# First cross attention: scores by head pairs in 64-row halves, one-row masks, a normalisation moved to ScalarE, weight sums and weight rounding placed elsewhere

## The chip, the cores and the metric

One Trainium2 chip, all eight of its cores (two dies of four). Each core has five engines that run their own instruction queues strictly in order and meet only at semaphores: TensorE (PE in the profile, with PEld for its weight loads), VectorE (DVE), ScalarE (ACT), GpSimd (POOL) and SyncE (SP, which here only issues transfers). The metric is the device time in microseconds of the slowest core, as the median of several runs.

## What is computed

Two decoder layers over `x` of shape (2, 2048, 512), with a context of 77 rows. This document is about the second block of the first layer, a cross attention of 16 heads of 32 columns, and about what is prepared inside it for the block behind it, a feed-forward block whose weights are rounded to -1, 0 or 1 and whose activations are rounded to integers.

```python
x = x + L0_attn(layernorm(x))            # attention 1
# cross attention: Q from the normalised x, K and V from the context
Q, K, V = heads(layernorm(x) @ Wq), heads(ctx @ Wk), heads(ctx @ Wv)   # 16 heads of 32
scores = einsum('bhqd,bhkd->bhqk', Q, K) / sqrt(32)
scores = where(mask == 0 or k > q, -inf, scores)     # k < 77, q < 2048
x = x + concat(softmax(scores) @ V) @ Wo
# feed-forward block
wq = clip(round(w / mean(|w|)), -1, 1)               # of w1 and of w2
xq = round(u * 127 / max|u|), u = rmsnorm(layernorm(x))
h = gelu(xq @ wq1 + b1);  x = x + (quantised h) @ wq2 + b2
```

Since there are 77 keys, the causal mask differs from row to row only in the first 128 rows; behind them every row has the same mask.

## The kernel before

Each core works on the 2048 rows of one batch element as 16 tiles of 128 rows, and keeps `x` in SBUF. The first blocks are `l0_attention` (tiles named a_), `l0_cross_attention` (x_) and `l0_ffn` (f_); a barrier of all engines stands between blocks. Inside a block every engine runs its own software pipeline: `run_stages` takes a list of (lag, stage) and in iteration i calls, in the list's order, stage(i - lag) for each. So the lists set the order on each engine by hand, and nothing reorders it. "Iteration" below is this i; tile t's stage of lag n runs in iteration t + n.

In the cross attention, one tile goes this way (lines are those of the profile):

- GpSimd multiplies what attention 1 left (`move`, L465); VectorE adds it to `x` and takes mean and variance (`statistics`, L496 to L503, lag 0); GpSimd makes 1/sqrt(var + eps) in two one-column operations (`layernorm_scale`, L471 and L473); VectorE writes the normalised tile (`normalise`, L509).
- TensorE transposes it (`turn_xn`, L696, lag 1); ScalarE and VectorE split it into a high and a low bf16 half (`high_xn` L652, `low_xn` L516).
- TensorE makes the queries, already transposed, with 48 matmuls (`queries`, L717, lag 2); ScalarE copies them out (`keep_qT`, L632).
- Scores (`score`, L732 and L733, lag 2): four banks of four heads. For each bank one matmul with the identity lays down the mask (128x308, bf16), and one f32 matmul of 128 rows, counted as two instructions, adds the product with a block-diagonal `keys` in which three quarters are zero. `score([0, 1])` and `score([2, 3])` share two banks, so the second pair waits for the exponentials of the first.
- VectorE takes each row's maximum (`tops`, L525); ScalarE makes 16 exponentials with their sums (`exponentials`, L643); VectorE divides (`divide`, L534 and L536).
- TensorE transposes the probabilities (`turn`, L744, lag 3), ScalarE copies them out in four pieces (`keep_pT`, L663, first pieces 0 and 1, later 2 and 3), TensorE multiplies with the values (`mix_first`, `mix_last`, L757).
- ScalarE and VectorE split the result (`high_a` L670, `low_a` L545), TensorE projects it (`out_projection`, L707, 12 matmuls, lag 4), VectorE adds it to `x` (`residual`, L551).

For the next block the same block also does this:

- ScalarE sums |w| over the eight chunks of the two feed-forward weights (`weight_sums`, L678, two in each of iterations 0 to 3); TensorE, VectorE make the means (iterations 4 and 5).
- VectorE scales and clips each chunk (`round_weights`, L572 and L574, iterations 7 to 14), GpSimd writes it as bf16 (`integers_of_weights`, L481).
- For the first eight tiles (EARLY), beginning AHEAD = 10 iterations behind, VectorE takes the statistics of the finished rows (L579, L587), GpSimd their roots (`two_norms`, six chained one-column operations, L397), VectorE normalises them (`new_normalise`, L593), finds the peak and scales (`peak`, `quantise`, L599 to L617), and ScalarE writes integers (`integers`, L684).

ScalarE's list before is keep_qT, high_xn, keep_pT of pieces 0 and 1, exponentials 0 and 1, integers, keep_pT of pieces 2 and 3, exponentials 2 and 3, high_a, weight_sums. TensorE's is queries, turn_xn, turn_first, score([0, 1]), out_projection, mix_first, score([2, 3]), mix_last.

## Time and profile before

| | |
|---|---|
| time, median of 3 runs | 1111.88 us (1111.04 to 1112.77) |
| profiled execution, its own time | 1109.29 us |
| its span, slowest core (of 1100.5 to 1107.5) | 1107.5 us |
| mean granted TensorE clock of that core | 0.955 |
| cross attention within the span | from about 167.7 to 401.5 us |
| TensorE busy over the span | 976.1 us (88%) |
| VectorE, ScalarE, GpSimd busy | 760.2 (69%), 649.0 (59%), 364.7 us (33%) |

The page of the profile gives busy time over the whole program, so it doesn't say which engine a stage waits for. For that, the timeline of one engine shows every instruction with its start, its duration and, in brackets, how long the engine sat idle before it and who ended that wait. TensorE's instructions overlap, so what one costs is read from the distance between starts. The granted clock is 1.00 at 2.4 GHz and 0.50 at 1.2 GHz.

### The profile page before, as it was taken

What the parts mean: (1) busy time and instruction counts of PE and PEld (TensorE: products, weight loads), DVE (VectorE), ACT (ScalarE), POOL (GpSimd) and SP (SyncE); (2) the same over time, 40 slices, a digit from 0 to 9 for tenths busy, and PEclk for the clock granted to TensorE, in tenths of its full rate; (3) what the DMA queues carried; (4) which work ended last, traced back from release to release, by engine and by line L of the source; (5) the groups of instructions that cost most, each with busy time, mean ns of one, the idle gap of its engine ahead of it and who ended that gap; (6) DMA issues with size and microseconds to landing.
All of it is one profiled execution on the core that took longest, in us unless ns stands there. A gap on an engine that the chain in (4) does not pass through costs nothing. (4 is left out here: it accounts for less than half of the span.)

```text
span 1107.5 us, 25000 instructions; the slowest of 8 cores (1100.5 to 1107.5 us)
## 1 busy us (share of the span) xinstructions
PE 976.1 (88%) x9707; PEld 656.5 (59%) x9707; DVE 760.2 (69%) x1565; ACT 649.0 (59%) x1422; POOL 364.7 (33%) x635
## 2 busy tenths in 40 slices
PE   3999985899988957988868999999999985999996
PEld 1454434666655623444437868777778764577885
DVE  4435425679999736798936888888888883556553
ACT  3334327877656727997956666766656632327663
POOL 2433432113334306688741022232232132342000
PEclk9999997999999978998998999999999996899999
DMA  8500900000000032000001000010000000614550
GB/s 263 161 2 4 301 0 1 1 2 2 1 2 2 2 112 89 1 1 1 1 17 68 2 2 3 2 40 3 2 2 3 2 2 5 212 39 145 187 167 36
DMA packets 13454, 52.24 MB, mean 47 GB/s; under 512 B 2635, under 2 KB 2891, under 8 KB 10008
## 3 DMA queue, kind: packets, MB, share of 16 engines
q1 hardware_dynamic: 12904, 47.49, 13.2%
q10 hardware_dynamic: 432, 3.15, 1.0%
q8 instruction: 78, 1.28, 0.5%
q14 instruction: 40, 0.33, 0.1%
HBM read 49.58 MB, written 1.05 MB: 46 GB/s over the span
## 5 line engine op out<-in xcount | busy, mean ns | idle before, releaser
L643 ACT ACTIVATE x_probs<-x_banks,x_ntop 128x77 f32<-128x77 f32 x256 | 79.2, 336 | 21.3 <-DVE x_ntop L525 21.3
L1115 PE MATMUL f_banks<-store_store,f_qhT 128*128 128x512 bf16 x256 | 59.5, 387 | 2.3 <-DVE all_x L1026 1.5
L1105 PE MATMUL f_banks<-store_first,f_qxT 128*128 128x512 bf16 x128 | 41.4, 407 | 22.6 <-ACT f_qxT L1041 22.6
L2255 DVE TENSOR_TENSOR store_store<-store_store 128x1024 bf16<-128x1024 f32 x30 | 37.2, 1240 | 27.9 <-ACT store_store L2333 27.8
L643 ACT ACTIVATION_READ_ACCUMULATOR x_probs<-x_banks,x_ntop 128x1 f32 x256 | 55.3, 216 | 0.0
L990 DVE SCALAR_TENSOR_TENSOR f_hid<-f_banks,store_scale,f_b 128x512 f32<-128x512 f32 x64 | 45.4, 746 | 13.3 <-DMA f_b<-in_b_f 8.5
L1850 PE MATMUL a_banks<-a_xh,store_wh 128*128 128x128 bf16 x512 | 50.5, 222 | 3.2 <-ACT a_v L1684 1.8
L2585 PE MATMUL l_banks<-all_x,store_store 128*128 128x256 bf16 x384 | 48.4, 277 | 4.2 <-DVE all_x L2311 3.2
L1850 PE MATMUL a_banks<-a_xl,store_wh 128*128 128x128 bf16 x512 | 50.2, 221 | 0.0
L1850 PE MATMUL a_banks<-a_xh,store_wl 128*128 128x128 bf16 x512 | 50.2, 221 | 0.0
L346 PE MATMUL a_banks<-a_wh,a_xh 128*128 128x512 bf16 x192 | 50.2, 384 | 0.0
L346 PE MATMUL a_banks<-a_wh,a_xl 128*128 128x512 bf16 x192 | 50.2, 384 | 0.0
L346 PE MATMUL a_banks<-a_wl,a_xh 128*128 128x512 bf16 x192 | 50.0, 383 | 0.0
L997 DVE TENSOR_REDUCE f_ah<-f_hid 128x1 f32<-128x2048 f32 x16 | 36.6, 2285 | 16.1 <-ACT f_hid L1053 15.8
L663 ACT COPY x_pT<-x_banks 77x512 f32<-77x512 f32 x64 | 35.0, 586 | 20.4 <-PE x_banks L744 20.4
L471 POOL TENSOR_TENSOR x_var_eps<-x_mv,all_eps 128x1 f32<-128x1 f32 x16 | 3.1, 191 | 132.6 <-DVE x_mv L503 132.6
L1115 PEld LDWEIGHTS f_banks<-store_store,f_qhT 128*128 128x128 bf16 x256 | 25.3, 99 | 33.6 <-issue 3.2
L235 DVE TENSOR_SCALAR l_q_hat<-a_banks,a_rnorm 128x512 f32<-128x512 f32 x16 | 12.0, 750 | 48.2 <-POOL a_rnorm L206 48.2
L1053 ACT ACTIVATE f_hid<-f_hid 128x2048 f32<-128x2048 f32 x16 | 30.6, 1910 | 23.0 <-DVE f_hid L990 23.0
L733 PE MATMUL x_banks<-l_keys,x_qT 128*128 128x308 f32 x128 | 43.9, 430 | 0.0
L2585 PEld LDWEIGHTS l_banks<-all_x,store_store 128*128 128x128 bf16 x384 | 37.7, 99 | 10.2 <-DVE all_x L2311 4.0
L744 PE MATMUL x_banks<-all_ident,x_probs 128*77 128x128 f32 x256 | 38.3, 282 | 4.6 <-DVE x_probs L536 4.6
(416 smaller groups left out, 2927.3 us busy)
## 6 DMA issues: line engine op xcount, KB each, us to landing
store_store<-in_w_f SPq DMA_DIRECT2D x32, 512.0 KB, 4.2
store_store<-in_w_f SPq DMA_DIRECT2D x8, 1024.0 KB, 17.4
all_x<-in_x SPq DMA_DIRECT2D x16, 256.0 KB, 3.2
store_store<-in_w_x SPq DMA_DIRECT2D x4, 1024.0 KB, 9.0
store_store<-in_w_a ACTq DMA_DIRECT2D x3, 1024.0 KB, 12.2
store_store<-in_w_x0q SPq DMA_DIRECT2D x1, 1024.0 KB, 8.2
store_store<-in_w_x0k SPq DMA_DIRECT2D x1, 1024.0 KB, 11.2
store_store<-in_w_x0v SPq DMA_DIRECT2D x1, 1024.0 KB, 12.9
```

Source lines behind the costliest of these rows:

```text
L346: mm = nc.tensor.matmul(bank, s[:, p, c, :], half[:, j, c, :], start=n + c == 0, stop=n == 2 and c == DC - 1)
L643: e = nc.scalar.activation(probs[:, p, h], psS(j)[:, n], ACT.Exp, bias=ntop[:, p, h:h + 1], accum_out=total[:, p, h:h + 1])
L663: nc.scalar.copy(pT[:, g % 2].rearrange("k n t -> k (n t)"), psP(g)).then_inc(pT_ready, 1)
L733: nc.tensor.matmul(psS(j), qT[:, p, j, :], x0.keys[:, j].rearrange("p (n k) -> p n k", n=HC), start=False, stop=True).then_inc(scores, 1)
L744: mm = nc.tensor.transpose(psP(g)[:, n * P:(n + 1) * P], probs[:, p, g * HC + n, :], ident[:])
L990: nc.vector.scalar_tensor_tensor(out=hid[:, p, cols], in0=psH(n), scalar=ffn.scale[:, t:t + 1], in1=b1[:, cols], op0=ALU.mult, op1=ALU.add ...
L997: nc.vector.tensor_reduce(ah[:, p, 0:1], hid[:, p], AX_X, ALU.max, apply_absolute_value=True).then_inc(toph_ready, 1)
L1105: mm = nc.tensor.matmul(psH(n), qxT[:, p, c, :], ffn.up(c)[:, n * D:(n + 1) * D], start=c == 0, stop=c == DC - 1)
L1115: mm = nc.tensor.matmul(psY, qhT[:, p, c, :], ffn.down(c), start=c == 0, stop=c == FC - 1)
L1850: mm = nc.tensor.matmul(bank[:, j * P:(j + 1) * P], w[:, weight, c, j * P:(j + 1) * P], s[:, p, c, :], start=n + c == 0, stop=n == 2 and c ...
L2255: nc.vector.tensor_tensor(wl[:, r].rearrange("p w c t -> p (w c t)"), raw[:, r], wh[:, r].rearrange("p w c t -> p (w c t)"), ALU.subtract) ...
L2585: mm = nc.tensor.matmul(psE(j), w[:, r, 1, j], s[:, g % 2], start=f == 0 and n == 0, stop=f == FC - 1 and n == 2, skip_group_check=True)
```

## The change

- **Scores.** `keys` no longer holds all four heads of a bank side by side, but two: head pairs of 64 rows. `score(q)` works on two banks at once: one matmul per bank lays down the mask, then four f32 matmuls with 64 rows each (rows 0 to 63 and 64 to 127 in turn, 154 columns, two instructions each) add the products. One semaphore step now stands for both banks. Heads come out in another order, which `head` and a permuted `Wo` undo.
- **Masks.** From tile 1 on, the mask matmul has one row (a row of ones times a row of the mask) in place of the 128-row identity.
- **Normalisation.** `layernorm_scale` on GpSimd grows from two one-column operations to four (it also makes -mean/sd), and the tile is written by ScalarE, between `integers` and `keep_pT` of pieces 2 and 3. `new_normalise` moves from VectorE to GpSimd.
- **Weight sums** move to ScalarE's last four iterations of attention 1; the means are made in iterations 0 and 1.
- **Rounding.** Chunks 0 to 3 in iterations 2 to 5, chunks 4 to 7 in iterations 14 to 17. AHEAD becomes 6, so the early tiles are quantised in iterations 8 to 15 (before: 12 to 19).
- **VectorE's list** is new: residual and statistics now stand ahead of rounding, peak and quantise.

```diff
@@ l0_attention, ScalarE
-                        nc.scalar.activation(x0.keys[r, :, g * K:(g + 1) * K],
+                        nc.scalar.activation(x0.keys[r, :, g % 2 * K:(g % 2 + 1) * K],
...
-            run_stages(act, [(1, high_x), (0, high_weights), (2, square_sums), (2, context)])
+            def weight_sums(t, p):
+                for u in range(2 * (t - SUMS_AT), 2 * (t - SUMS_AT) + 2) if t >= SUMS_AT else ():
+                    act.wait_ge(ffn_in[u // 4], 64)
+                    if u:
+                        act.wait_ge(x0.summed, u)
+                    nc.scalar.activation(ffn.ternary(1), ffn.raw(u), ACT.Abs,
+                                         accum_out=x0.sums[:, u // 4, u % 4:u % 4 + 1]).then_inc(x0.summed, 1)
+            run_stages(act, [(1, high_x), (0, high_weights), (2, square_sums), (2, context), (2, weight_sums)])
@@ l0_cross_attention
-        AHEAD = 10
+        AHEAD = 6
+        def chunk(stage):
+            return lambda t, p: stage(t) if t < FFN_CHUNKS // 2 else stage(t - FFN_CHUNKS) if t >= TB - FFN_CHUNKS // 2 else None
@@ GpSimd
-                nc.gpsimd.tensor_tensor(var_eps[:, p:p + 1], mv[:, p, 1:2], eps[:], ALU.add).then_inc(var_ready, 1)
-                reached(pool, var_ready, t)
-                nc.gpsimd.tensor_tensor(rstd[:, p:p + 1], var_eps[:, p:p + 1], minus_half[:, 0:1],
-                                        ALU.pow).then_inc(rstd_ready, 1)
+                steps = [(rs[:, p, 0:1], mv[:, p, 1:2], eps[:], ALU.add),
+                         (rs[:, p, 1:2], rs[:, p, 0:1], minus_half[:, 0:1], ALU.pow),
+                         (rs[:, p, 2:3], mv[:, p, 0:1], rs[:, p, 1:2], ALU.mult),
+                         (rs[:, p, 3:4], rs[:, p, 2:3], minus_one[:], ALU.mult)]
...
-            run_stages(pool, [(0, move), (0, layernorm_scale), (1, integers_of_weights), (AHEAD + 1, early(roots))])
+            run_stages(pool, [(0, move), (0, layernorm_scale), (AHEAD + 1, early(roots)), (AHEAD + 1, early(new_normalise)),
+                              (3, chunk(integers_of_weights))])
@@ VectorE
-            run_stages(dve, [(1, low_xn), (2, tops([0, 1])), (0, weight_means), (1, round_weights),
-                             (AHEAD, early(new_statistics)), (AHEAD + 2, early(new_normalise)),
-                             (AHEAD, early(new_mean_and_variance)), (AHEAD + 2, early(peak)),
-                             (AHEAD + 2, early(quantise)), (4, residual), (0, statistics),
-                             (2, tops([2, 3])), (0, normalise), (2, divide(0)), (2, divide(1)), (3, low_a)])
+            run_stages(dve, [(1, low_xn), (2, tops([0, 1])), (0, once(weight_sum)), (1, once(weight_means)),
+                             (4, residual), (0, statistics), (2, chunk(round_weights)),
+                             (AHEAD + 2, early(peak)), (AHEAD + 2, early(quantise)),
+                             (AHEAD, early(new_statistics)), (AHEAD, early(new_mean_and_variance)),
+                             (2, tops([2, 3])), (2, divide(0)), (2, divide(1)), (3, low_a)])
@@ ScalarE
+            def normalise(t, p):
+                reached(act, rs_ready, t, 4, 4)
+                freed(act, xnT_psum, t)
+                nc.scalar.activation(xn[:, p, :], x[:, t], ACT.Identity, scale=rs[:, p, 1:2],
+                                     bias=rs[:, p, 3:4]).then_inc(xn_ready, 1)
...
             run_stages(act, [(2, keep_qT), (1, high_xn), (3, keep_pT([0, 1])), (2, exponentials([0, 1])),
-                             (AHEAD + 2, early(integers)), (3, keep_pT([2, 3])), (2, exponentials([2, 3])), (3, high_a), (0, weight_sums)])
+                             (AHEAD + 2, early(integers)), (0, normalise), (3, keep_pT([2, 3])), (2, exponentials([2, 3])),
+                             (3, high_a)])
@@ TensorE
-            def score(chunks):
+            def score(q):
                 def stage(t, p):
...
+                    for r, rows in enumerate(pairs):
+                        if t == 0:
+                            nc.tensor.matmul(psS(r), identb[:], x0.bias[:, 0].unsqueeze(1).to_broadcast([P, HC, K]),
+                                             start=True, stop=False)
                         else:
+                            one = slice(rows.start, rows.start + 1)
+                            nc.tensor.matmul(psS(r), ones16[one], x0.bias[one, 1].unsqueeze(1).to_broadcast([1, HC, K]),
+                                             start=True, stop=False)
+                    for c in range(2):
+                        for r, rows in enumerate(pairs):
+                            mm = nc.tensor.matmul(psS(r)[:, 2 * c:2 * c + 2], qT[rows, p, 2 * q + c],
+                                                  x0.keys[rows, 2 * q + c].rearrange("p (n k) -> p n k", n=2),
+                                                  start=False, stop=c == 1)
+                    mm.then_inc(scores, 1)
```

How the order of instructions changes is seen at two places. First ScalarE, one iteration in which an early tile is made into integers (x_qT to x_ah are the stages of its list; `all_own` is written by `integers`, `x_xn` by the normalisation). Before:

```order
L632 COPY x_qT<-x_banks 128x512
L652 CAST x_xh<-x_banks 128x512
L663 COPY x_pT<-x_banks 77x512 x2
L643 ACTIVATE x_probs,x_total<-x_banks,x_ntop 128x77 x8
L684 ACTIVATE all_own<-x_new_xn 128x512
L663 COPY x_pT<-x_banks 77x512 x2
L643 ACTIVATE x_probs,x_total<-x_banks,x_ntop 128x77 x8
L670 CAST x_ah<-x_banks 128x512
```

And now:

```order
L660 COPY x_qT<-x_banks 128x512
L680 CAST x_xh<-x_banks 128x512
L691 COPY x_pT<-x_banks 77x512 x2
L671 ACTIVATE x_probs,x_total<-x_banks,x_ntop 128x77 x8
L703 ACTIVATE all_own<-x_new_xn 128x512
L653 ACTIVATE x_xn<-all_x,x_rs 128x512
L691 COPY x_pT<-x_banks 77x512 x2
L671 ACTIVATE x_probs,x_total<-x_banks,x_ntop 128x77 x8
L698 CAST x_ah<-x_banks 128x512
```

The normalisation (x_xn) has come in ahead of the second pair of x_pT copies; in iterations without an early tile it stands there alone.

Second VectorE, the middle of such an iteration, from the quantising (x_bound, then x_new_xn) to the maxima (x_ntop). Before:

```order
L599 TENSOR_REDUCE x_bound<-x_new_xn 128x1
L606 TENSOR_SCALAR x_bound<-x_bound,x_new_rs 128x1
L609 RECIPROCAL x_bound<-x_bound 128x1
L612 TENSOR_SCALAR store_scale<-x_bound,store_unit 128x1
L614 TENSOR_SCALAR x_bound<-x_bound,x_new_rs 128x1
L617 TENSOR_SCALAR x_new_xn<-x_new_xn,x_bound 128x512
L551 TENSOR_TENSOR all_x<-x_banks,all_x 128x512
L496 TENSOR_TENSOR all_x<-all_x,x_moved 128x512
L62 COPY all_carried<-all_minus_half 128x1
L499 BN_STATS x_stats<-all_x 128x6
L62 COPY all_carried<-all_minus_half 128x1
L503 BN_AGGR x_mv<-x_stats 128x2
```

And now:

```order
L580 TENSOR_TENSOR all_x<-x_banks,all_x 128x512
L532 TENSOR_TENSOR all_x<-all_x,x_moved 128x512
L63 COPY all_carried<-all_minus_half 128x1
L535 BN_STATS x_stats<-all_x 128x6
L63 COPY all_carried<-all_minus_half 128x1
L539 BN_AGGR x_mv<-x_stats 128x2
L620 TENSOR_REDUCE x_bound<-x_new_xn 128x1
L627 TENSOR_SCALAR x_bound<-x_bound,x_new_rs 128x1
L630 RECIPROCAL x_bound<-x_bound 128x1
L633 TENSOR_SCALAR store_scale<-x_bound,store_unit 128x1
L635 TENSOR_SCALAR x_bound<-x_bound,x_new_rs 128x1
L638 TENSOR_SCALAR x_new_xn<-x_new_xn,x_bound 128x512
```

The residual (the first all_x) and the statistics have moved from behind the quantising to ahead of it; in iterations 14 and 15 the rounding stands between the statistics and the quantising.

## Rows read from the trace of the kernel before

**Rows 1.** timeline, TensorE, iterations 6, 7: start, us, instruction, count [idle before]

```profile
232.92 1.02 PE L707 MATMUL x_banks<-l_wh,x_ah 128*128 128x512 bf16 x4
...
239.39 0.40 PE L717 MATMUL x_banks<-x_xh,l_wh 128*128 128x128 bf16 x4
...
243.39 0.30 PE L732 MATMUL x_banks<-l_bias,all_identb 128*128 128x308 bf16 x1
...
244.71 1.02 PE L707 MATMUL x_banks<-l_wh,x_ah 128*128 128x512 bf16 x4
...
250.59 0.64 PE L757 MATMUL x_banks<-x_pT,l_values 77*32 77x128 f32 x16
```

**Rows 2.** timeline of TensorE, output projections of tiles 0 and 12

```profile
208.17 1.09 PE L707 MATMUL x_banks<-l_wh,x_ah 128*128 128x512 bf16 x4
...
365.27 1.03 PE L707 MATMUL x_banks<-l_wh,x_ah 128*128 128x512 bf16 x4
```

**Rows 3.** timelines of three engines, iteration 5, projection to statistics

```profile
221.14 1.02 PE L707 MATMUL x_banks<-l_wh,x_ah 128*128 128x512 bf16 x4 [0.73 <-DVE x_mean L560]
...
223.93 0.69 DVE L551 TENSOR_TENSOR all_x<-x_banks,all_x 128x512 f32<-128x512 f32 x1 [2.67 <-PE x_banks L707]
...
226.36 0.19 POOL L471 TENSOR_TENSOR x_var_eps<-x_mv,all_eps 128x1 f32<-128x1 f32 x1 [10.84 <-DVE x_mv L503]
```

**Rows 4.** timelines of VectorE and GpSimd, iteration 12: normalisation, chained one-column operations

```profile
302.95 2.12 DVE L509 TENSOR_SCALAR x_xn<-all_x,x_mv,x_rstd 128x512 f32<-128x512 f32 x1 [0.19 <-POOL x_rstd L473]
...
304.75 0.36 POOL L397 TENSOR_TENSOR x_new_rs<-x_new_mv,all_eps 128x1 f32<-128x1 f32 x1
...
306.43 0.62 POOL L397 TENSOR_TENSOR x_new_rs<-x_new_rs,all_eps 128x1 f32<-128x1 f32 x1
```

**Rows 5.** groups by line, ScalarE: count, busy us, mean ns, idle before

```profile
L1597 ACT ACTIVATE a_xn<-all_x,a_rs 128x512 f32<-128x512 f32 x16 | 13.0, 815 | 4.1 <-POOL a_rs L1331 4.1
...
L678 ACT ACTIVATE store_first<-store_store 128x2048 bf16<-128x2048 f32 x8 | 15.4, 1921 | 7.2 <-PEq L87 6.8
```

**Rows 6.** timelines of ScalarE and TensorE, iteration 12, the wait for an integer tile

```profile
314.70 0.63 ACT L684 ACTIVATE all_own<-x_new_xn 128x512 bf16<-128x512 f32 x1 [3.52 <-DVE x_new_xn L617]
...
315.24 1.05 ACT L663 COPY x_pT<-x_banks 77x512 f32<-77x512 f32 x2
...
315.85 0.91 PE L757 MATMUL x_banks<-x_pT,l_values 77*32 77x128 f32 x16 [1.57 <-ACT x_pT L663]
...
316.70 0.40 PE L717 MATMUL x_banks<-x_xh,l_wh 128*128 128x128 bf16 x4
```

**Rows 7.** timeline of VectorE, iteration 12: rounding, quantising, residual, statistics

```profile
308.92 1.28 DVE L572 TENSOR_SCALAR store_store<-store_store,x_w_inv 128x2048 f32<-128x2048 f32 x1
...
311.38 0.69 DVE L579 BATCH_NORM_STATS2 x_new_stats<-all_x 128x6 f32<-128x512 f32 x1
...
312.80 0.65 DVE L599 TENSOR_REDUCE x_bound<-x_new_xn 128x1 f32<-128x512 f32 x1
...
314.58 0.68 DVE L551 TENSOR_TENSOR all_x<-x_banks,all_x 128x512 f32<-128x512 f32 x1
...
316.85 0.83 DVE L525 TENSOR_REDUCE x_ntop<-x_banks 128x4 f32<-128x308 f32 x2
```

**Rows 8.** timeline of TensorE, first scores of tiles 1 and 2

```profile
193.13 0.31 PE L732 MATMUL x_banks<-l_bias,all_identb 128*128 128x308 bf16 x1 [2.40 <-ACT x_qT L632]
...
205.63 0.44 PE L732 MATMUL x_banks<-l_bias,all_identb 128*128 128x308 bf16 x1 [2.81 <-ACT x_qT L632]
```

**Rows 9.** windows: us, PE, PEld, DVE, ACT, POOL busy (count), PEclk, DMA, GB/s

```profile
205.00:206.00 1.00, 0.36 (x2) 0.37 (x3) 0.00 (x0) 1.00 (x5) 0.00 (x0) 0.50 0.00 0
```

**Rows 10.** timeline of TensorE, second attention, matmuls of 64 rows

```profile
705.37 1.10 PE L1887 MATMUL a_banks<-store_store,a_qT 64*64 64x128 f32 x32
```

**Rows 11.** timelines of ScalarE and VectorE, the end of attention 1

```profile
160.28 0.59 ACT L302 COPY store_first<-a_banks 128x512 f32<-128x512 f32 x1 [1.90 <-PE a_banks L346]
...
166.03 0.69 DVE L271 TENSOR_SCALAR l_gf<-a_banks 128x512 f32<-128x512 f32 x1 [4.38 <-PE a_banks L371]
```

More of the change, by code:

```diff
@@ L28 @@
 CONTEXT_AT = 5
+SUMS_AT = TB - 4
 F = 4 * D
@@ L377, in __init__ @@
     def __init__(self, ph):
-        self.keys = ph.sb("keys", [P, DC, HC * K])
+        self.keys = ph.sb("keys", [P, DC, 2 * K])
         self.values = ph.sb("values", [K, H, DK])
+        self.sums = ph.sb("sums", [P, 2, 4])
+        self.summed = ph.sem("summed")
         self.bias = ph.sb("bias", [P, 2, K], BF16)
@@ L421, in l0_cross_attention @@
         al = ph.sb("al", [P, 2, DC, P], BF16)
-        sums = ph.sb("sums", [P, 2, 4])
         sum1 = ph.sb("sum1", [P, 2])
@@ L670, in high_a @@
                 nc.scalar.copy(ah[:, p].rearrange(flat), psV).then_inc(ah_ready, 1)
-            def weight_sums(t, p):
-                for u in range(2 * t, min(2 * t + 2, FFN_CHUNKS)):
-                    act.wait_ge(ffn.arrived[u // 4], 64)
-                    if u:
-                        act.wait_ge(summed, u)
-                    nc.scalar.activation(ffn.ternary(0), ffn.raw(u), ACT.Abs,
-                                         accum_out=sums[:, u // 4, u % 4:u % 4 + 1]).then_inc(summed, 1)
             def integers(t, p):
@@ L719, in queries @@
                 mm.then_inc(qT_psum, 1)
-            def score(chunks):
+            def score(q):
                 def stage(t, p):
-                    if 0 in chunks:
+                    if q == 0:
                         reached(pe, qT_ready, t)
-                    for j in chunks:
-                        if j < 2:
-                            freed(pe, exp_ready, t, j + 3, DC, back=1)
-                        else:
-                            reached(pe, exp_ready, t, j - 1, DC)
-                        mask = x0.bias[:, 0 if t == 0 else 1].unsqueeze(1).to_broadcast([P, HC, K])
-                        nc.tensor.matmul(psS(j), identb[:], mask, start=True, stop=False)
-                        nc.tensor.matmul(psS(j), qT[:, p, j, :], x0.keys[:, j].rearrange("p (n k) -> p n k", n=HC),
-                                         start=False, stop=True).then_inc(scores, 1)
+                        freed(pe, exp_ready, t, DC, DC, back=1)
+                        if t == 0:
+                            pe.wait_ge(ones_made, 1)
+                    else:
+                        reached(pe, exp_ready, t, 2, DC)
+                    for r, rows in enumerate(pairs):
+                        if t == 0:
+                            nc.tensor.matmul(psS(r), identb[:], x0.bias[:, 0].unsqueeze(1).to_broadcast([P, HC, K]),
+                                             start=True, stop=False)
+                        else:
+                            one = slice(rows.start, rows.start + 1)
[7 more added lines that the diff above has]
+                    mm.then_inc(scores, 1)
                 return stage
@@ L772, in mix_last, with weight_sum @@
                 mix(3, t, p).then_inc(attnT_psum, 1)
-            def weight_sum(t, p):
-                if t == MEAN_AT:
-                    pe.wait_ge(sum_ready, 1)
-                    pe.wait_ge(x_added, MEAN_AT - 4)
-                    nc.tensor.matmul(psW, ones[:], sum1[:], start=True, stop=True).then_inc(sum_psum, 1)
-            run_stages(pe, [(0, weight_sum), (2, queries), (1, turn_xn), (3, turn_first), (2, score([0, 1])),
-                            (4, out_projection), (3, mix_first), (2, score([2, 3])), (3, mix_last)])
+            def weight_sum():
+                pe.wait_ge(sum_ready, 1)
+                nc.tensor.matmul(psW, ones[:], sum1[:], start=True, stop=True).then_inc(sum_psum, 1)
+            run_stages(pe, [(0, once(weight_sum)), (2, queries), (1, turn_xn), (3, turn_first), (2, score(0)),
+                            (4, out_projection), (3, mix_first), (2, score(1)), (3, mix_last)])
 class FfnWeights:
```

96 lines of the change are left out of this document (49 added, 47 removed).

## The prediction

> **What bounds the kernel now.** I read the timeline of TensorE through the cross attention first, then the idle notes on it, then the other engines where TensorE waits. In iterations 6 and 7 TensorE never waits: from one output projection to the next are 244.71 - 232.92 = 11.79 us, and the next one is made of queries and two sets of transposes (239.39 to 243.39, 4.00), the first scores (243.39 to 244.71, 1.32), and the rest [rows 1]. So there the matmuls are the bound. Over the whole middle, from the output projection of tile 0 (iteration 4) to that of tile 12 (iteration 16), 365.27 - 208.17 = 157.10 us pass in 12 iterations [rows 2], 13.1 each: TensorE is not alone. In iteration 12 it waits 1.57 us for a copy on ScalarE, which stood behind an integer tile, which had itself waited 3.52 us for VectorE [rows 6]. At the start it waited 2.40 and 2.81 us for the query copy, which stood behind weight sums [rows 8], and after the second of these the granted clock was 0.50 [rows 9].
>
> **A loop that the change closes.** The engines run in order, so I follow what the new lists make wait for what, in one iteration, counted from the first matmul of the output projection. VectorE adds the residual when the projection is done, 2.79 later (221.14 to 223.93), and in the same list the statistics follow; GpSimd begins its roots 2.43 later (226.36) [rows 3]. It now makes four chained operations; four of the same kind took 306.43 - 304.75 = 1.68 [rows 4]. At 6.90 ScalarE can normalise. This instruction exists elsewhere, at 0.815 us [rows 5]; neighbours there hand over about 0.09 before the end (0.63 long, next start after 0.54, [rows 6]), so 0.73, and at 7.63 come the copies of pieces 2 and 3, which now stand behind it. From the first of these to the next queries are 316.70 - 315.24 = 1.46 [rows 6]: the last mix waits for them. Queries start at 9.09, queries and transposes take 4.00 [rows 1], the scores come, and then the next output projection. Before, the normalisation stood on VectorE behind all this and nothing queued up for it that the last mix needs; now what is queued behind it on ScalarE is those copies, the second exponentials and the copy of the result.
>
> **Scores.** Before 1.32 for a pair of banks [rows 1]. The bounds are 1.32 (the 64-row halves run one after the other) and 0.66 (fully side by side). The nearest row is the 64-row matmul of the second attention: 32 of 128 columns in 1.10 us with four tiles in use at once [rows 10], 0.27 ns per column. Here two fit, so I double it: 8 instructions x 154 columns x 0.54 = 0.66, and 0.19 for two masks of 308 columns: 0.85, nearer to that row than to 1.32. That gives TensorE back 0.47 twice per iteration, but only the first pair lies on the loop; the second is hidden in the wait.
>
> By the Trainium skill ("TensorEngine Tiling (Array Packing)", Key Properties) a change of the tiling mode drains the array, and the change adds such changes around each group of scores. No row here prices that drain alone; charged in full it would push 0.85 toward 1.32, which is the upper bound already in the sum.
>
> **One iteration.** Plain (6 and 7): 6.90 + 0.73 + 1.46 + 4.00 + 0.85 = 13.94, where the matmuls alone would need 11.79 - 0.94 = 10.85. With an early tile (8 to 13), the integers stand ahead of the normalisation and wait for quantising, which stands behind the statistics on VectorE: 2.79 to the residual, 316.85 - 314.58 = 2.27 through the statistics, 314.58 - 312.80 = 1.78 for peak and quantise [rows 7], 0.12 to ScalarE and 0.54 there [rows 6], then 0.73 + 1.46 + 4.00 + 0.85: 14.54. In iterations 14 and 15 a chunk is rounded in between, 311.38 - 308.92 = 2.46 [rows 7]: 17.00. In 4 and 5 the rounding comes behind the statistics and meets GpSimd's four operations. A one-column operation took 0.36 instead of 0.19 next to a normalisation on VectorE, which itself grew to 2.12 next to GpSimd [rows 3, 4]. Bounds: 0 (no meeting) and 2.46 (the four wait for the whole rounding); I take the middle, 1.23: 15.17.
>
> The Trainium skill ("SBUF — State Buffer", Who interferes with whom) says that VectorE and GpSimd share a port pair as an exclusive lock, held for a whole instruction by the one that came first. [Rows 4] agree. By that rule alone the upper bound would hold in these two iterations, 2.5 us more in the sum.
>
> Sum of the 12: 2 x 15.17 + 2 x 13.94 + 6 x 14.54 + 2 x 17.00 = 179.5, against 157.1: **+22.4**. What goes off VectorE (normalisations, 2.12 at worst [rows 4]) and TensorE therefore earns nothing here: neither is the bound any more.
>
> **The start.** The weight sums leave iterations 0 to 3: 8 x 1.92 us of ScalarE [rows 5], of which TensorE felt 2.40 + 2.81 us [rows 8], and the half clock made the scores up to the first projection last 208.17 - 205.63 = 2.54 instead of 1.32 [rows 2, 8]: 6.4 at best. Against that, rounding of chunks 0 and 1 (2.46 each) now stands ahead of the second maxima of tiles 0 and 1, on which the next query copy waits, normalisations stand in front of the exponentials, and GpSimd's list begins with two small fills: 4.9, 1.5 and, by guess for fills and longer roots, 1.6: up to +8 in all. I take -1.5, bounds -6.4 and +1.6.
>
> **Costed at nothing.** The sums in attention 1: two per iteration, 3.84 us of ScalarE, ahead of the next high-half copy, which is needed only when a projection of 36 matmuls ends (four take about 1.0, [rows 1], so some 8 us). The last two start behind the copy that ends at 160.28 + 0.59 = 160.87 and end near 164.8, before VectorE's last step at 166.03 [rows 11]. Without that cover: up to 3.9. new_normalise and the chunks on GpSimd stand behind its four operations, and nothing needs them before the next iteration. From iteration 16 on there is no normalisation and no integer tile: the end stays as it is.
>
> **The clock.** In the 12 iterations TensorE would have been ready for the last mix 250.59 - 244.71 = 5.88 after the projection's start [rows 1], now 5.41, and gets its copy 0.61 after their start [rows 6], at 8.24, 8.84 or 11.30: waits of 2.8, 3.4 and 5.9 us. A wait of 2.40 left the clock full (the mask matmul behind it took 0.31), one of 2.81 halved it (0.44) [rows 8, 9]. One halving cost 1.22 (2.54 against 1.32), and everything behind the wait lies on the loop. Bounds 0 and 12 x 1.22 = 14.6; I take five, +6.
>
> **Sum.** +22.4 - 1.5 + 6 = +27. The profiled execution took 1109.29 us, so 1136 for it; the median of the runs is 2.6 above that execution, so 1139 as a median, 2.4% slower.
>
> **Rivals.**
> - *The loop doesn't close; TensorE stays the bound (faster).* Were the four operations done by 4.1 us (so that normalisation, 0.73, and copies, 0.61, end by the 5.41 at which the last mix wants them), an iteration would cost 10.9 to 11: 12 x 10.95 = 131.4, that is -25.7 and -1.5: 1085. For it: VectorE would have room without normalisations. Against: the residual alone begins at 2.79 and the statistics end 2.43 later [rows 3], and both lists name that order.
> - *Every wait halves the clock.* +14.6 in place of 6: 1148, and with the full lock in iterations 4 and 5, 1150. For it: waits of 3.4 us and over are longer than the one that halved it.
> - *The halves don't run side by side* (the change doesn't do what it says): 0.47 more in each of 12: +5.6, 1145. Against: [rows 10].
> - *Same.* The loop closes, but its terms are so much smaller that the start pays for it.
>
> **How the numbers follow.** Forecast (the loop bounds, clock partly halved) 66%: its own range has at the bottom a score of 0.66, no lock, no halving and the best start: 4 x 13.75 + 6 x 14.35 + 2 x 16.81 = 174.7, +17.6 - 6.4 = +11, 1123; at the top a lock and score in full, 187.6, +30.5 + 1.6 + 14.6: 1158. Clock rival 12%, serial halves 9%, faster 10%, same 3%. The likeliest gives 1139. From 1117, a little under the bottom for terms that I may have overcharged, to 1156, all but the faster and same cases and the extreme top are in. A measurement of this kernel can tell about 0.2% from no change. Faster 0.10, same 0.03, slower 0.87.
>
> **What would show it.** In the trace of the changed kernel: a wait of TensorE ahead of each last mix, named after ScalarE's copies, of 2.8 us in iterations 6 and 7, 3.4 in 8 to 13, nearly 6 in 14 and 15; on ScalarE, an idle note ahead of the normalisation naming GpSimd, or ahead of the integers naming VectorE; 13.9, 14.5 and 17.0 us from projection to projection; a score pair in about 0.85; granted clocks of 0.50 behind some waits; no weight sums in the cross attention and the same end of attention 1. I am wrong if TensorE stays without waits, or if statistics are done before the residual's projection.

## The result, and the profile after

The changed kernel takes 1160.48 us as a median (1158.02 to 1163.05) against 1111.88 for the kernel before in the same comparison: a ratio of 1.0437 (1.0407 to 1.0468), 48.6 us slower. Some executions of these kernels run some per cent slower, at a lower granted clock on one die or both; they are left out of all medians and ratios here. The sign was forecast; the size was not (1139, 1117 to 1156). The profiled execution took 1161.1 us, its slowest core spans 1159.2 us, and the mean granted clock there is 0.924, against 0.955 before.

Nearly all of it arose between the output projections of tile 0 and tile 12. These two rows of the timeline of TensorE answer to [rows 2] (a row that counts three matmuls of four begins some 0.2 late; the fourth has no record):

```profile
211.25 0.81 PE L727 MATMUL x_banks<-l_wh,x_ah 128*128 128x512 bf16 x3 [0.16 <-issue]
...
416.51 0.81 PE L727 MATMUL x_banks<-l_wh,x_ah 128*128 128x512 bf16 x3 [0.16 <-issue]
```

416.51 - 211.25 = 205.26 us, where 157.10 were: +48.2 of the 51.7 by which the two spans differ (3.1 lie ahead of it: 211.25 against 208.17). By iteration, from projection to projection:

| iteration | 4, 5 | 6, 7 | 8 to 13 | 14, 15 | sum of 12 |
|---|---|---|---|---|---|
| before | 12.97, 11.78 | 11.79, 12.63 | 12.5 to 15.3 | 14.93, 11.78 | 157.1 |
| forecast, at full clock | 15.17 | 13.94 | 14.54 | 17.00 | 179.5 |
| after | 17.89, 17.49 | 13.87, 13.87 | 16.37 to 17.05 | 19.97, 20.88 | 205.3 |

The loop is there as forecast. This is TensorE in iteration 6 (as [rows 1]): the wait ahead of the last mix ends when ScalarE copies a piece, and the next projection comes 13.87 us behind this one. The last two rows are GpSimd's first operation and ScalarE's normalisation in the same iteration.

```profile
246.63 0.81 PE L727 MATMUL x_banks<-l_wh,x_ah 128*128 128x512 bf16 x3 [0.16 <-issue]
...
251.00 0.31 PE L757 MATMUL x_banks<-l_bias,x_ones 1*128 1x308 bf16 x2
251.24 0.80 PE L761 MATMUL x_banks<-l_keys,x_qT 64*128 64x154 f32 x8
...
254.37 0.91 PE L787 MATMUL x_banks<-x_pT,l_values 77*32 77x128 f32 x16 [2.33 <-ACT x_pT L691]
255.21 0.40 PE L737 MATMUL x_banks<-x_xh,l_wh 128*128 128x128 bf16 x4
...
257.90 0.61 PE L716 MATMUL x_banks<-all_ident,x_xn 128*128 128x128 f32 x4
...
259.31 0.31 PE L757 MATMUL x_banks<-l_bias,x_ones 1*128 1x308 bf16 x2
...
260.50 0.81 PE L727 MATMUL x_banks<-l_wh,x_ah 128*128 128x512 bf16 x3 [0.16 <-issue]
...
251.65 0.19 POOL L501 TENSOR_TENSOR x_rs<-x_mv,all_eps 128x1 f32<-128x1 f32 x1 [10.57 <-DVE x_mv L539]
...
253.03 0.81 ACT L653 ACTIVATE x_xn<-all_x,x_rs 128x512 f32<-128x512 f32 x1 [3.44 <-POOL x_rs L501]
```

Iteration 11, with an early tile, shows where the forecast failed. ScalarE waits for VectorE's quantising, then writes the integers, normalises and only then copies; TensorE's wait is 3.21, and now its queries take 338.96 - 334.24 = 4.72 us instead of 257.90 - 255.21 = 2.69 (timelines of ScalarE and TensorE):

```profile
331.31 0.63 ACT L703 ACTIVATE all_own<-x_new_xn 128x512 bf16<-128x512 f32 x1 [3.79 <-DVE x_new_xn L638]
331.85 0.80 ACT L653 ACTIVATE x_xn<-all_x,x_rs 128x512 f32<-128x512 f32 x1
332.55 1.04 ACT L691 COPY x_pT<-x_banks 77x512 f32<-77x512 f32 x2
...
333.17 1.14 PE L787 MATMUL x_banks<-x_pT,l_values 77*32 77x128 f32 x16 [3.21 <-ACT x_pT L691]
334.24 0.61 PE L737 MATMUL x_banks<-x_xh,l_wh 128*128 128x128 bf16 x4
...
338.96 0.61 PE L716 MATMUL x_banks<-all_ident,x_xn 128*128 128x128 f32 x4
```

The windows say why. Columns as in [rows 9]; the third number from the end is the granted clock. Behind the wait of 2.33 (iteration 6) it stays at 1.00, behind that of 3.21 (iteration 11) it is 0.50 for the mix and nearly all the queries:

```profile
253.00:256.00 3.00, 1.58 (x30) 1.11 (x31) 2.47 (x3) 2.97 (x12) 3.00 (x2) 1.00 0.00 0
...
332.00:334.00 2.00, 0.83 (x16) 0.40 (x16) 1.82 (x6) 2.00 (x6) 1.74 (x5) 0.50 0.03 8
334.00:336.00 2.00, 2.00 (x25) 1.77 (x18) 0.00 (x0) 2.00 (x15) 2.00 (x2) 0.50 0.03 8
336.00:338.00 2.00, 2.00 (x22) 2.00 (x20) 1.90 (x3) 0.50 (x2) 1.03 (x1) 0.50 0.00 0
338.00:339.00 1.00, 1.00 (x16) 1.00 (x14) 0.30 (x1) 0.00 (x0) 0.00 (x0) 0.73 0.00 0
```

In iteration 4 rounding on VectorE meets GpSimd's one-column operations. The first two of these take 1.14 and 1.55 us where iteration 6 has 0.19 and 0.55, so the normalisation starts at 219.59 (timelines of VectorE, GpSimd, ScalarE):

```profile
216.10 1.25 DVE L600 TENSOR_SCALAR store_store<-store_store,x_w_inv 128x2048 f32<-128x2048 f32 x1
217.39 1.23 DVE L602 TENSOR_SCALAR store_store<-store_store 128x2048 f32<-128x2048 f32 x1
...
216.26 1.14 POOL L501 TENSOR_TENSOR x_rs<-x_mv,all_eps 128x1 f32<-128x1 f32 x1 [11.57 <-DVE x_mv L539]
217.48 1.55 POOL L501 TENSOR_TENSOR x_rs<-x_rs,all_minus_half 128x1 f32<-128x1 f32 x1
219.10 0.19 POOL L501 TENSOR_TENSOR x_rs<-x_mv,x_rs 128x1 f32<-128x1 f32 x1
...
219.59 0.81 ACT L653 ACTIVATE x_xn<-all_x,x_rs 128x512 f32<-128x512 f32 x1 [5.38 <-POOL x_rs L501]
```

Over the block the group of the mixes on the page of the profile has 48.2 us of idle time ahead of it, where there were 5.2 before; that it equals the loss is chance, since part of that wait replaces TensorE work that went away, and the half clock is not in it (the kernel before, then the changed one):

```profile
L757 PE MATMUL x_banks<-x_pT,l_values 77*32 77x128 f32 x512 | 25.0, 285 | 5.2 <-ACT x_pT L663 5.0
...
L787 PE MATMUL x_banks<-x_pT,l_values 77*32 77x128 f32 x512 | 29.7, 327 | 48.2 <-ACT x_pT L691 48.1
```

### The profile page after: what moved, and what is told of

Its sections match the earlier page's. It is cut to its first block and busy times, and to the rows that moved or that the text cites. A ratio compares the mean times of both kernels' runs of the same rounds, so it can differ in the third digit from the quotient of the medians.

```text
span 1159.2 us, 25236 instructions; the slowest of 8 cores (1148.8 to 1159.2 us)
## 1 busy us (share of the span) xinstructions
PE 984.9 (85%) x9767; PEld 674.2 (58%) x9835; DVE 743.9 (64%) x1541; ACT 657.2 (57%) x1438; POOL 400.1 (35%) x677
## 3 DMA queue, kind: packets, MB, share of 16 engines
q1 hardware_dynamic: 12904, 47.49, 12.5%
## 5 line engine op out<-in xcount | busy, mean ns | idle before, releaser
L787 PE MATMUL x_banks<-x_pT,l_values 77*32 77x128 f32 x512 | 29.7, 327 | 48.2 <-ACT x_pT L691 48.1
L2283 DVE TENSOR_TENSOR store_store<-store_store 128x1024 bf16<-128x1024 f32 x30 | 37.2, 1240 | 27.9 <-ACT store_store L2361 27.8
L501 POOL TENSOR_TENSOR x_rs<-x_mv,all_eps 128x1 f32<-128x1 f32 x16 | 8.7, 545 | 133.1 <-DVE x_mv L539 133.1
L787 PEld LDWEIGHTS x_banks<-x_pT,l_values 77*32 77x32 f32 x512 | 11.1, 118 | 64.8 <-ACT x_pT L691 55.3
L1025 DVE TENSOR_REDUCE f_ah<-f_hid 128x1 f32<-128x2048 f32 x16 | 36.6, 2285 | 16.0 <-ACT f_hid L1081 15.7
L1565 DVE TENSOR_TENSOR store_memory<-a_banks,store_memory 32x132 f32<-32x132 f32 x128 | 36.8, 288 | 6.7 <-PE a_banks L1858 3.6
L1133 PE MATMUL f_banks<-store_store,f_qxT 128*128 128x512 bf16 x123 | 39.8, 404 | 0.3
```

Of the source, the lines that this page charges most:

```text
L787: mm = nc.tensor.matmul(psV[n * DK:(n + 1) * DK, g * P:(g + 1) * P], x0.values[:, head(g, n)], pT[:, g % 2, n, :], start=True, stop=True)
L1025: nc.vector.tensor_reduce(ah[:, p, 0:1], hid[:, p], AX_X, ALU.max, apply_absolute_value=True).then_inc(toph_ready, 1)
L1133: mm = nc.tensor.matmul(psH(n), qxT[:, p, c, :], ffn.up(c)[:, n * D:(n + 1) * D], start=c == 0, stop=c == DC - 1)
L1565: nc.vector.tensor_tensor(block, psM[r, :, g], block, ALU.add).then_inc(m_ready, 1)
L2283: nc.vector.tensor_tensor(wl[:, r].rearrange("p w c t -> p (w c t)"), raw[:, r], wh[:, r].rearrange("p w c t -> p (w c t)"), ALU.subtract) ...
```

## The experiments

"Start" is the time from the first transposes of the block to the first output projection, "middle" the 12 iterations from there, both on the slowest core of the profiled execution, and in brackets as the mean of its eight cores. Each comparison has its own runs of the kernel before (medians 1111.1 to 1111.9).

| kernel | median us | ratio to before (95%) | start | middle |
|---|---|---|---|---|
| before | 1111.9 | 1 | 34.96 (35.0) | 157.1 (157.6) |
| after | 1160.5 | 1.0437 (1.0407 to 1.0468) | 36.58 (35.4) | 205.3 (206.2) |
| normalisation last | 1141.3 | 1.0258 (1.0233 to 1.0283) | 31.72 (32.4) | 191.6 (189.7) |
| statistics first | 1128.6 | 1.0154 (1.0127 to 1.0180) | 35.23 (35.7) | 171.9 (171.6) |
| TensorE kept busy | 1142.0 | 1.0265 (1.0246 to 1.0284) | 35.80 (35.7) | 185.2 (185.0) |
| before, ScalarE normalises | 1175.4 | 1.0564 (1.0539 to 1.0589) | 45.27 (44.8) | 211.3 (208.7) |
| before, new scores | 1113.9 | 1.0021 (1.0011 to 1.0031) | 36.62 (36.4) | 159.7 (158.2) |
| before, sums in attention 1 | 1102.4 | 0.9918 (0.9902 to 0.9934) | 27.80 (27.4) | 157.4 (157.4) |
| open loop | 1098.2 | 0.9872 (0.9851 to 0.9892) | 32.81 (32.1) | 146.3 (145.5) |
| open loop, rounding moved | 1094.5 | 0.9851 (0.9832 to 0.9871) | 31.43 (32.1) | 142.3 (142.2) |
| the same, old scores | 1090.7 | 0.9820 (0.9801 to 0.9840) | 28.84 (27.9) | 144.5 (144.5) |

The theory: the loop through residual, statistics, normalisation and copies sets the iteration, and its waits halve the clock. Rivals: the new matmuls or the moved rounding are slow; or the queries are slow for another reason than the clock.

**Is the loop the cause? Two ways to open it, one to close it in the kernel before.**

```diff
 ScalarE
-    (AHEAD + 2, early(integers)), (0, normalise), (3, keep_pT([2, 3])), (2, exponentials([2, 3])), (3, high_a)
+    (AHEAD + 2, early(integers)), (3, keep_pT([2, 3])), (2, exponentials([2, 3])), (3, high_a), (0, normalise)
```

> The changed kernel with one edit: on ScalarE the normalisation stands last in the list, behind the copy of the attention result, and no longer ahead of the copies of pieces 2 and 3. Loop theory (the copies that the last mix needs are queued behind an instruction that needs the residual of the same iteration): in iterations 6 and 7 the wait ahead of the last mix goes and 13.87 us fall to about 10.9; iterations 4 and 5 from 17.7 to about 13; iterations 8 to 13 keep the integers ahead of the copies, so they lose the 0.73 of the normalisation and perhaps the half clock: 13.8 to 16.1 instead of 17.0; iterations 14 and 15 16.3 to 19 instead of 20.4. In all 23 to 42 us less: 1118 to 1137. Rival (the loss is in the new small matmuls of the scores, in the one-row masks or in the moved rounding, and not in the place of the normalisation): 1155 to 1165, with the waits moved to another instruction.

Measured: 1141.31, 19 us less, but not the 23 expected. The wait ahead of the mix is gone in iterations 6 and 7, and a smaller one appeared that was not foreseen: the transposes of the next tile wait for the normalisation, which still stands behind this iteration's residual. Timeline of TensorE, iterations 4 and 6:

```profile
216.83 1.11 PE L716 MATMUL x_banks<-all_ident,x_xn 128*128 128x128 f32 x4 [2.83 <-ACT x_xn L653]
...
246.75 0.66 PE L716 MATMUL x_banks<-all_ident,x_xn 128*128 128x128 f32 x4 [1.23 <-ACT x_xn L653]
```

So the loop was moved to another wait and not opened. The start gained 36.58 - 31.72 = 4.9 (3.0 in the means of eight cores): in the filling iterations, too, the normalisation had stood ahead of the copies and exponentials.

```diff
 VectorE
-    (4, residual), (0, statistics), (2, chunk(round_weights)),
+    (0, statistics), (4, residual), (2, chunk(round_weights)),
```

> The changed kernel with one edit: in VectorE's list the statistics of the new tile stand ahead of the residual instead of behind it, so the normalisation on ScalarE no longer waits for the projection of the same iteration. Loop theory: the normalisation is ready 2.8 us or more earlier, iterations 6 and 7 take about 11.2, 4 and 5 about 12.8 (the rounding then stands behind GpSimd's four operations), 8 to 13 about 12.9 (quantising no longer stands behind the statistics), 14 and 15 about 15.4: 35 to 49 us less, 1111 to 1125. Rival (place of the normalisation doesn't matter, other parts of the change cost the time): about 1160.

Measured: 1128.55, 32 us less from exchanging two neighbours. Iterations 6 and 7 take 11.36 and 11.35 without a wait. Iterations 8 to 13 keep a wait of 1.57 (integers behind quantising) and take 13.1 to 15.9, because most of these waits still halve the clock; that is the miss of some 4 us.

```diff
 GpSimd, the kernel before
-    var + eps, then ** -0.5                      # two one-column operations
+    var + eps, ** -0.5, * mean, * -1             # four
 ScalarE
-    (AHEAD + 2, early(integers)), (3, keep_pT([2, 3])), ...
+    (AHEAD + 2, early(integers)), (0, normalise), (3, keep_pT([2, 3])), ...
 VectorE
-    (2, tops([2, 3])), (0, normalise), (2, divide(0)), ...
+    (2, tops([2, 3])), (2, divide(0)), ...
```

> The kernel before with one part of the change alone: GpSimd makes four one-column operations in place of two, and ScalarE normalises, ahead of the copies of pieces 2 and 3, as in the changed kernel; VectorE no longer normalises. Scores, masks, sums, rounding and lists are those of before. Loop theory: this part alone closes the loop. VectorE's list of before has more ahead of the statistics than the changed one, so the waits are at least as long, in all 16 iterations but the last: 31 us more at full clock and up to 54 with half clocks, 1143 to 1166. Rival (it needs the new place of the statistics, the new scores or the moved rounding too): at most 1120.

Measured: 1175.40, more than the whole change and 9 above the range expected. The middle grew by 54.2, the upper end of what was expected; the start, which the expectation left out, by 10.3, with a wait of 5.31 for a query copy. So this part alone suffices, and the rival that new scores, masks or rounding are needed falls.

**Is it the clock that made the waits dear?**

```diff
 TensorE
-    (3, mix_first), (2, score(1)), (3, mix_last)
+    (3, mix_first), (2, score(1)), (1, keep_busy), (3, mix_last)
+def keep_busy(t, p):   # waits for low_xn, then 18, 10, 13 or 24 of these, by iteration
+    nc.tensor.matmul(psT, identb[:], x0.wh[:, 0, 0], start=True, stop=True)
```

> The changed kernel with work added that changes nothing else: in TensorE's wait ahead of the last mix, behind the second scores, it multiplies an identity with 512 columns of a weight 18 times in iterations 4 and 5, 10 times in 6 and 7, 13 in 8 to 13 and 24 in 14 and 15, into a bank that nobody reads at that time; no output depends on it. Clock theory (the waits halve the granted clock, and mix and queries at half rate cost about 2.3 us in each of some ten iterations): the clock stays at 1.00 there, the iterations fall from 17.7, 17.0 and 20.4 to about 15.5, 14.6 and 17.5, iterations 6 and 7 stay at 13.9, in all 20 to 25 us less: 1135 to 1140. Rival (queries are slow there for another reason, such as weights or operands that arrive late): no change, 1155 or more, queries still 4.7 us.

Measured: 1141.95, 18.5 us less by adding work, 2 us short of the expectation, since iteration 15 was not filled (24 matmuls left 1.66 us of wait and, on seven of the eight cores, a half clock). Timeline of TensorE, iteration 11: the 13 added matmuls, then mix and queries, the queries in 325.52 - 322.83 = 2.69, with the granted clock at 1.00 (timeline, then windows as in [rows 9]):

```profile
318.71 2.98 PE L814 MATMUL x_banks<-l_wh,all_identb 128*128 128x512 bf16 x13
321.99 0.91 PE L787 MATMUL x_banks<-x_pT,l_values 77*32 77x128 f32 x16 [0.30 <-ACT x_pT L691]
322.83 0.40 PE L737 MATMUL x_banks<-x_xh,l_wh 128*128 128x128 bf16 x4
...
325.52 0.61 PE L716 MATMUL x_banks<-all_ident,x_xn 128*128 128x128 f32 x4
...
323.00:325.00 2.00, 2.00 (x39) 2.00 (x37) 0.09 (x1) 2.00 (x14) 2.00 (x2) 1.00 0.04 8
```

The iterations take 15.82 (4, 5), 13.87 (6, 7), 14.75 (8 to 13) and 17.21 (14): this is the loop at full clock, and the difference to the changed kernel is the price of the clock. The rival of slow queries falls.

**What are the other parts worth?**

```diff
 the kernel before
-    score([0, 1]), score([2, 3])   # a bank at a time, 128 rows
+    score(0), score(1)             # two banks at a time, 64-row halves, one-row masks
```

> The kernel before with the scores of the changed kernel alone: head pairs of 64 rows, one-row masks, the heads in the new order; normalisation, sums, rounding and all lists as before. Prediction's price: 0.47 less for each pair of banks, 0.94 an iteration wherever TensorE bounds it, so 9 to 15 us less over 16 iterations: 1097 to 1103. Price as the trace of the changed kernel shows it (a pair about 0.97 us, mixes and transposes a little later, 11.35 instead of 11.79 in an iteration without a wait): at most 7 us less, and less where TensorE waits for probabilities or copies: 1106 to 1111. Rival (the halves run one after the other): 1111 to 1113.

Measured: 1113.89, 1.0021 (1.0011 to 1.0031): no gain, rather a small loss. Where TensorE bounds, in iterations 5 and 6, an iteration falls from 11.79 to 11.2; but in 8 and 9 TensorE then waits 1.12 for probabilities instead of 0.5, in 12 to 14 some 2.2 for copies instead of 1.57, and in iteration 10 the granted clock falls to 0.50 behind a wait of 1.12 for probabilities (14.90 us; only one other core has that, six take 13.43). Iteration 4 takes 15.08 instead of 12.97, with the clock at 0.50 in its projection. In the start, one hand-over for two banks costs 3.18 us where two cost 1.49 and 0.40. Timeline of TensorE of this kernel:

```profile
186.44 0.44 PE L740 MATMUL x_banks<-l_bias,all_identb 128*128 128x308 bf16 x2 [3.18 <-ACT x_probs L650]
...
258.46 1.10 PE L761 MATMUL x_banks<-all_ident,x_probs 128*77 128x128 f32 x8 [1.12 <-DVE x_probs L543]
```

```diff
 ScalarE, the kernel before
-    cross attention: (3, high_a), (0, weight_sums)
+    cross attention: (3, high_a)
+    attention 1: (2, context), (2, weight_sums)       # its last four iterations
```

> The kernel before with the weight sums alone moved to the last four iterations of attention 1; the means, the rounding and all lists stay. Prediction's price of the start (TensorE felt 2.40 and 2.81 us of the sums and a half clock): the first output projection comes 2.5 to 6.4 us earlier after the end of attention 1, attention 1 ends as before: 1106 to 1110. Rival (the start is set by something else, such as VectorE or the first normalisations, or attention 1 ends later by up to 3.9): 1111 to 1116.

Measured: 1102.35, 9 us less and 4 better than the best expected: the start shrinks by 34.96 - 27.80 = 7.2 (7.6 in the means of eight cores). In the whole change this gain was hidden by what else went into the start.

**A version that beats both.**

```diff
 VectorE
-    residual, statistics, rounding, peak, quantise, new_statistics, new_mean_and_variance, tops([2, 3]), divide(0), divide(1), low_a
+    statistics, residual, tops([2, 3]), divide(0), rounding, peak, quantise, low_a, new_statistics, new_mean_and_variance, divide(1)
 ScalarE
-    integers, normalise, keep_pT([2, 3]), exponentials([2, 3]), high_a
+    keep_pT([2, 3]), normalise, exponentials([2, 3]), high_a, integers
```

> The changed kernel with other lists and nothing else: VectorE takes the statistics ahead of the residual, the second maxima and the first division right behind it, then rounding, peak and quantise, the low half of the attention result, the new statistics and the second division; ScalarE copies pieces 2 and 3 ahead of the normalisation, and writes the integers last. Loop theory: what the last mix needs no longer stands behind anything that needs the residual of the same iteration, so TensorE has no wait in iterations 6 to 13 and takes 11.35 us there, 11.4 to 12.5 in 4, 5, 14 and 15, at full clock: some 65 to 69 us less than the changed kernel, 1090 to 1100, faster than before. Rival (other parts, such as GpSimd's 2.1 us tile or ScalarE's 10.3 us an iteration, close another loop): waits in other places, 1112 or more.

Measured: 1098.22, faster than before. Iterations 4 to 13 take 11.20 to 11.73 with no wait above 0.46. In 14 and 15 the query copy waits behind integers, which wait for quantising, which stands behind rounding: 14.64 and 17.52. Timelines of ScalarE and TensorE, end of iteration 14:

```profile
333.17 0.63 ACT L703 ACTIVATE all_own<-x_new_xn 128x512 bf16<-128x512 f32 x1 [2.56 <-DVE x_new_xn L638]
333.71 0.57 ACT L660 COPY x_qT<-x_banks 128x512 f32<-128x512 f32 x1
...
334.33 0.44 PE L757 MATMUL x_banks<-l_bias,x_ones 1*128 1x308 bf16 x2 [2.64 <-ACT x_qT L660]
```

```diff
 rounding
-    chunks 0 to 3 in iterations 2 to 5, chunks 4 to 7 in 14 to 17
+    chunks 0 to 4 in iterations 3 to 7, chunks 5 to 7 in 16 to 18
```

> The kernel with the open loop and one more edit: five chunks are rounded in iterations 3 to 7 and three in 16 to 18, in place of 2 to 5 and 14 to 17, so that no rounding stands ahead of quantising in 14 and 15, and none in iteration 2. Theory (the waits of 2.64 and 3.09 us for the query copy in 14 and 15 come from integers that stand behind a quantising that stands behind rounding): iterations 14 and 15 fall from 14.64 and 17.52 to about 11.5, iteration 16 from 12.97 to about 11.2, and the first output projection comes 1 to 3 us earlier: 11 to 14 us less, 1084 to 1088. Rival (14 and 15 wait for something else, or the rounding in 6, 7 and at the end costs as much there): 1094 to 1100.

Measured: 1094.49. Iterations 14 and 15 fall to 11.45 and 11.65 as expected, but 6 and 7 rise from 11.20 to 11.99, and 8 and 9 to 13.16 and 13.15, with a wait of 1.71 for the query copy in 8 and the granted clock at 0.50 behind it. The mean start does not change (32.1). So the theory of 14 and 15 is confirmed and the time lies in the rival's range: the rounding costs elsewhere. One of the three runs of the open loop took 1094.58, so a gain over it is not shown either.

> The same kernel as the last one (open loop, rounding in 3 to 7 and 16 to 18), but with the scores and masks of the kernel before: one bank at a time, 128 rows, a 128-row mask, a hand-over for each bank. Theory (with no other wait TensorE bounds the loop, and there the new scores earn 0.3 to 0.6 an iteration): 0.3 to 0.6 more in each of 12 iterations, 11.7 to 11.8 each, and a first output projection up to 2 us earlier because each bank is handed on by itself: 2 to 6 us more than the last one, 1087 to 1093. Rival (the new scores earn nothing anywhere): equal or less.

Its edit puts the `score` and `keys` of the kernel before into the last kernel. Measured: 1090.71, not 2 to 6 us more but 4 less: the forecast fails. The intervals of the two ratios overlap, but the runs do not (1090.22 to 1092.13 against 1094.39 to 1095.48 in the same comparison). An undisturbed iteration is 11.78 with the old scores, 11.45 with the new, so the rival that the new scores earn nothing anywhere falls too, and the middle is 2.2 longer; but the start is 2.6 shorter on these cores, and 4.1 in the means of eight.

## Why the prediction was right or wrong

**Right: where the bound lies, and the loop that the change closes.** The waits stand where they were forecast, named after the copies: 2.33 (forecast 2.8), 3.21 (3.4), 5.67 and 6.95 (5.9). A plain iteration takes 13.87, forecast 13.94. In part that is luck, since errors cancel: GpSimd's four operations took 253.03 - 251.65 = 1.38 where I had 1.68, queries with transposes 259.31 - 255.21 = 4.10 (4.00), the scores about 1.0 (0.85). The edits to the order show that the loop is the cause: opened, it gives back up to 62 us (1160.5 to 1098.2); closed in the kernel before, it costs 63.5 (1111.9 to 1175.4). One reading of the kernel before was wrong: in iteration 7 TensorE did wait, 0.63 us for probabilities (12.63 us in all).

**Nearly right: one iteration.** At full clock, by the kernel with TensorE kept busy, the 12 are 2 x 15.82 + 2 x 13.87 + 6 x 14.75 + 17.21, and for iteration 15, which it did not fill, 17.21 + 1.28, as the last step of quantising took 1.77 there and 0.49 in iteration 14: 183.6, or +26.5 against a forecast of +22.4. Core 3 of that execution kept the full clock in iteration 15, and there it took 18.48, the middle 183.5. Of the 4.1 missed, 1.3 lie in iterations 4 and 5: for the meeting of VectorE and GpSimd I took 1.23 between 0 and 2.46, and it is 15.82 - 13.87 = 1.95. Another 1.3 lie in iterations 8 to 13 (14.75 for 14.54). And 1.5 fell in iteration 15, nearly all the long quantising, which ran beside GpSimd's rounded chunks, costed at nothing.

The Trainium skill ("SBUF — State Buffer", Who interferes with whom) has the shared pair held for the whole instruction by the one that came first. The 1.14 and 1.55 us of operations that otherwise take 0.19 and 0.55 agree in kind; the full price of 2.46 that I worked out by that rule was not paid. The two were held up by 0.95 and 1.00, together 1.95, and each ended just behind the scaling that had begun before it (217.40 behind 217.35, 219.03 behind 218.62).

**Wrong, and the step that failed: "The clock", five halvings at 1.22, +6.** Changed kernel less the loop at full clock is 205.3 - 183.6 = **21.7 us**: ten halvings (all iterations but 6 and 7) of 1.6 to 2.8, a mean of 2.2. That is 15.7 more than the +6, most of the 21.5 us by which the median was missed. Both factors were too small, and the upper bound with them: 12 x 1.22 = 14.6 was no bound, because 1.22 came from a place where only a group of scores ran at half clock ahead of the projection. Here mix and queries stand behind the wait: the queries alone grew by 4.72 - 2.69 = 2.03. The price of a halving has to be read from what runs behind the wait, not from one other halving. The rival "every wait halves the clock" had the count nearly right (wholly right on cores 1, 5 and 6, where iterations 6 and 7 were halved too: 15.49 and 15.17) and the same wrong price; with 2.2 it would have come out at 1112 + 22.4 - 1.5 + 26 = 1159.

**Wrong in its parts, small in sum: the start.** Forecast -1.5, measured 36.58 - 34.96 = +1.6 on the slowest cores. But the cores of one execution of the kernel before lie between 34.0 and 36.7, so the means of eight are the better measure: 35.4 - 35.0 = +0.4, within the bounds. By them the sums gave 7.6 (I had 6.4 at best). Against that stand 1.4 for the coarser hand-over of the scores, which I had not listed, and 3.0 for normalisations ahead of the exponentials, charged at 1.5. The remaining 3.6 were not taken apart, and that these parts add up is assumed. Rounding was charged with up to 4.9; in the open loop, taking it out of iteration 2 changed the mean start by nothing (32.1 both), so what the rest is stays open.

**The scores** ran side by side: 260.50 - 259.31 = 1.19, less the 0.2 by which that row begins late, about 1.0 for a pair, where I took 0.85 and 1.32 was. No row had the 0.19 that I added for the two masks; they took 251.24 - 251.00 = 0.24, the products the rest. The rival "halves don't run side by side" falls. But an iteration bound by TensorE got 0.6 shorter and not 0.94.

The Trainium skill ("TensorEngine Tiling (Array Packing)", Key Properties) has a change of tiling mode drain the array. That would fit the missing part; no run here prices it alone.

**Costed at nothing:** the sums in attention 1 are indeed hidden. The last one ends at 165.66 + 0.19 = 165.85, ahead of VectorE's last step (timelines of ScalarE and VectorE, changed kernel, as [rows 11]):

```profile
165.66 0.19 ACT L329 ACTIVATION_READ_ACCUMULATOR store_first<-store_store 128x1 f32 x1
...
167.46 0.69 DVE L272 TENSOR_SCALAR l_gf<-a_banks 128x512 f32<-128x512 f32 x1 [4.82 <-PE a_banks L381]
```

This step starts 1.4 later than before (166.03), but over the eleven kernels it starts anywhere from 165.55 to 167.70, with the sums in attention 1 at either end, so the 1.4 can't be put down to them. In the means of eight cores the block's first transposes begin 0.2 later than before (172.6 against 172.4), and 1.0 later in the kernel with the sums alone (173.5): a small effect is not ruled out.

## What to carry to other kernels

On an in-order engine, look for an instruction that needs this iteration's last result and stands ahead of one that the bound engine needs in this iteration: exchanging two lines of such a list was worth 32 us, while faster matmuls were worth nothing. If a change makes TensorE wait in every iteration, charge each wait with half-clock work for what stands directly behind it (here 2.2 us an iteration on top of the wait), and read that price from those instructions. Undo a bundle part by part: here the sums alone gave 9 us, which the rest of the bundle buried. And read more than one core: the starts and the half clocks of one execution differ between its cores, and a single one gave +1.6 where the mean is +0.4.

## What the runs showed of the hardware that was not expected

Two waits of equal length need not have the same effect on the clock. In the kernel with the statistics first, iterations 10 and 11 both wait 1.57 us (timeline of TensorE) and take 13.11 and 15.89 us:

```profile
295.69 0.91 PE L787 MATMUL x_banks<-x_pT,l_values 77*32 77x128 f32 x16 [1.57 <-ACT x_pT L691]
...
308.79 1.13 PE L787 MATMUL x_banks<-x_pT,l_values 77*32 77x128 f32 x16 [1.57 <-ACT x_pT L691]
```

Its windows have the granted clock at 1.00 behind the first and at 0.50 behind the second:

```profile
296.00:298.00 2.00, 1.95 (x40) 1.64 (x36) 0.41 (x1) 2.00 (x14) 2.00 (x2) 1.00 0.03 8
...
310.00:312.00 2.00, 2.00 (x21) 2.00 (x20) 0.28 (x2) 2.00 (x13) 1.42 (x2) 0.50 0.03 8
```

In the changed kernel, waits of 2.33 us twice left it at 1.00 on the core read here, and in the same execution the same waits halved it on cores 1, 5 and 6. Timeline of TensorE and windows of core 1, iteration 6:

```profile
247.29 0.91 PE L787 MATMUL x_banks<-x_pT,l_values 77*32 77x128 f32 x16 [2.33 <-ACT x_pT L691]
...
250.00:252.00 2.00, 2.00 (x22) 2.00 (x21) 1.60 (x3) 0.62 (x3) 0.00 (x0) 0.50 0.03 8
```

So the length of one wait did not tell what the clock would do; the forecast had set two rows, 2.40 and 2.81, against each other as if it did. What decides was not tested.

GpSimd writes the normalised early tile of 128x512 in 2.33 us, where VectorE took 0.53 in the kernel before, and where GpSimd itself takes 1.92 for a rounded chunk of four times as many columns. Work beside it on VectorE is not the reason: with VectorE idle it still took 2.07 (TensorE kept busy, 368.93 to 371.00). No wait of TensorE in the middle is named after it (groups by line, GpSimd, changed kernel):

```profile
L512 POOL TENSOR_SCALAR x_new_xn<-all_x,x_new_mv,x_new_rs 128x512 f32<-128x512 f32 x8 | 18.7, 2334 | 0.0
...
L506 POOL TENSOR_SCALAR store_store<-store_store 128x2048 bf16<-128x2048 f32 x6 | 11.5, 1924 | 23.5 <-DVE store_store L602 23.5
```
